# A graph network on one core: the linear part's norm in closed form, fused masks, first buckets and prefix ahead of it, a row of ones by ScalarE

## The diff under test

In `linear`, the squared norm of the Moebius sum is taken as (x2 + 2xy + y2) / den in place of a sum over the products of the coefficients; the constant 1 is added in later operations (`y2p` holds y2 + 1), and the root is asked for before AC and BC are worked out. In the artanh, the polynomial is divided by its leading coefficient, and each comparison with SMALL is one operation with the product behind it. `bucket_edges` of groups 0 and 1 and `prefix` of group 0, with a PSUM bank of its own, stand ahead of `linear(0)`. The row of ones in HT is written by ScalarE, ahead of its copies into HT, and not by GpSimd; the counts of constants waited for go down by one.

```diff
@@ -215,7 +216,12 @@
         def bank(n):
             return PS[:, 512 * n:512 * n + 512]
 
-        prefix_ps = bank(0)[:, 0:GT * EB].rearrange("p (t b) -> p t b", b=EB)
+        prefix_ps, first_prefix_ps = (bank(n)[:, 0:GT * EB].rearrange("p (t b) -> p t b", b=EB) for n in (0, 5))
+
+        def prefix_of(g):
+
+            return first_prefix_ps if isinstance(g, int) and g == 0 else prefix_ps
+
         slots_ps = bank(1)[:, 0:FIELDS * EB].rearrange("p (f b) -> p f b", b=EB)
         agg_ps = bank(2)[:, 0:W]
         row_t_ps = bank(3)[0:2 * EB, 0:NS]
...
@@ -549,10 +555,8 @@
             pool.affine_select(out=before[:, :], in_=before[:, :], compare_op=ALU.not_equal, fill=OWN,
                                base=0, pattern=[[-1, 128]], channel_multiplier=1).then_inc(consts_set, 1)
             pool.wait_ge(consts_set, 13)
-            pool.memset(HT[F:F + 1, :, :], 1.0).then_inc(consts_set, 1)
+            pool.memset(ZQ[:, :], 0.0).then_inc(consts_set, 1)
             pool.wait_ge(consts_set, 14)
-            pool.memset(ZQ[:, :], 0.0).then_inc(consts_set, 1)
-            pool.wait_ge(consts_set, 15)
 
             pool.wait_ge(src_cast, 1)
             pool.tensor_scalar(u[1], u[0], -float(NB // 2), 1.0 / NB, ALU.add, ALU.mult).then_inc(src_step, 1)
...
@@ -734,7 +738,8 @@
 
             squares_of_norm()
             square(C[:, :, :], A[:, :, :])
-            sc.wait_ge(consts_set, 15)
+            sc.wait_ge(consts_set, 14)
+            nc.scalar.activation(HT[F:F + 1, :, :], ones[0:1, 0:PN].unsqueeze(1).broadcast_to([1, NB, PN]), ACT.Copy)
             copy_ht(0)
             sc.wait_ge(rest_set, 1)
             nc.scalar.activation(fieldT[:, :, 3, :], twice(u[3]), ACT.Copy).then_inc(w_second, 1)
...
@@ -925,7 +930,7 @@
             def linear(l):
 
                 y = yb[P_, l, :].unsqueeze(1).broadcast_to([PN, NB, F])
-                y2 = y2s[P_, l:l + 1]
+                y2, y2_and_1 = y2s[P_, l:l + 1], y2p[P_, l:l + 1]
                 tt(row(T), row(S), row(S), ALU.mult)
                 ve.wait_ge(mu_ps, l + 1)
                 ask_square()
...
@@ -947,39 +952,34 @@
                 tt(row(T), row(T), row(S), ALU.mult)
 
                 tt(row(SS), row(NX), row(NX), ALU.mult)
-                tt(row(T3), row(T), row(Z), ALU.mult)
-                ts(row(T3), row(T3), 2.0, ALU.mult, 1.0, ALU.add)
+                link(ve.scalar_tensor_tensor(row(T3), row(T), 2.0, row(Z), ALU.mult, ALU.mult))
                 link(ve.scalar_tensor_tensor(row(T1), row(SS), y2, row(T3), ALU.mult, ALU.add))
-                ts(row(T1), row(T1), MIN_NORM, ALU.max)
+                ts(row(T1), row(T1), 1.0, ALU.add, MIN_NORM, ALU.max)
                 link(ve.reciprocal(row(T1), row(T1)))
-                link(ve.scalar_tensor_tensor(row(AC), row(T3), y2, row(T), ALU.add, ALU.mult))
+
+                link(ve.scalar_tensor_tensor(row(T2), row(T3), y2, row(SS), ALU.add, ALU.add))
+                tt(row(T2), row(T2), row(T1), ALU.mult)
+                post(ve.tensor_scalar(a_, row(T2), MIN_NORM, None, ALU.max))
+                link(ve.scalar_tensor_tensor(row(AC), row(T3), y2_and_1, row(T), ALU.add, ALU.mult))
                 ts(row(BC), row(SS), -1.0, ALU.mult, 1.0, ALU.add)
                 tt(both(AC), both(AC), each(T1), ALU.mult)
-
-                tt(both(T1), both(AC), both(Q_), ALU.mult)
-                link(ve.scalar_tensor_tensor(row(T1), row(T2), 2.0, row(T1), ALU.mult, ALU.add))
-                tt(row(T1), row(T1), row(AC), ALU.mult)
-                tt(row(T2), row(BC), row(BC), ALU.mult)
-                link(ve.scalar_tensor_tensor(row(T2), row(T2), y2, row(T1), ALU.mult, ALU.add))
-
-                ask(ve.tensor_scalar(a_, row(T2), MIN_NORM, None, ALU.max))
+                take()
                 ts(row(NX), s_, MAXNORM, ALU.min)
                 ts(row(T2), row(NX), -1.0, ALU.mult, 1.0, ALU.add)
                 link(ve.reciprocal(row(T2), row(T2)))
                 link(ve.reciprocal(row(T1), s_))
                 post(ve.scalar_tensor_tensor(a_, row(NX), 1.0, row(T2), ALU.add, ALU.mult))
                 tt(row(T3), row(NX), row(NX), ALU.mult)
-                ts(row(ATN), row(T3), ARTANH[0], ALU.mult)
-                for c in ARTANH[1:]:
-                    link(ve.scalar_tensor_tensor(row(ATN), row(ATN), c, row(T3), ALU.add, ALU.mult))
-                link(ve.scalar_tensor_tensor(row(ATN), row(ATN), 1.0, row(NX), ALU.add, ALU.mult))
-                ts(row(T2), row(NX), SMALL, ALU.is_lt)
-                tt(row(ATN), row(ATN), row(T2), ALU.mult)
-                ts(row(T2), row(NX), SMALL, ALU.is_ge, 0.5, ALU.mult)
+                lead = ARTANH[0]
+                link(ve.scalar_tensor_tensor(row(ATN), row(T3), ARTANH[1] / lead, row(T3), ALU.add, ALU.mult))
+                for c in ARTANH[2:]:
+                    link(ve.scalar_tensor_tensor(row(ATN), row(ATN), c / lead, row(T3), ALU.add, ALU.mult))
+                link(ve.scalar_tensor_tensor(row(ATN), row(ATN), 1.0 / lead, row(NX), ALU.add, ALU.mult))
+                link(ve.scalar_tensor_tensor(row(ATN), row(NX), SMALL, row(ATN), ALU.is_lt, ALU.mult))
                 take()
-                tt(row(T2), row(T2), s_, ALU.mult)
-                tt(row(ATN), row(ATN), row(T2), ALU.add)
-                tt(row(ATN), row(ATN), row(T1), ALU.mult)
+                link(ve.scalar_tensor_tensor(row(T2), row(NX), SMALL, s_, ALU.is_ge, ALU.mult))
+                link(ve.scalar_tensor_tensor(row(ATN), row(T2), 0.5 / lead, row(ATN), ALU.mult, ALU.add))
+                link(ve.scalar_tensor_tensor(row(ATN), row(ATN), lead, row(T1), ALU.mult, ALU.mult))
                 tt(both(AC), both(AC), each(ATN), ALU.mult)
                 for b in PIECES:
                     tt(A[:, b, :], MU[:, b, :], wide(row(AC), b), ALU.mult)
...
@@ -1046,6 +1046,7 @@
             tt(yb[P_, :, :], yb[P_, :, :], rows[P_, T, 0:2].unsqueeze(2).broadcast_to([PN, 2, F]), ALU.mult)
             tt(ysq[P_, :, :], yb[P_, :, :], yb[P_, :, :], ALU.mult)
             link(ve.tensor_reduce(y2s[P_, :], ysq[P_, :, :], X, ALU.add))
+            ts(y2p[P_, :], y2s[P_, :], 1.0, ALU.add)
 
             ve.wait_ge(primed, 1)
             ve.wait_ge(fields_set, 2)
...
@@ -1075,7 +1076,7 @@
 
                 ve.wait_ge(prefix_done, nth(g))
                 with nc.allow_low_precision(reason="a rank below 256 is exact"):
-                    nc.vector.tensor_reduce(rankT[:, bass.ds(g * GTP, GT)], prefix_ps, X, ALU.max).then_inc(rank_set, 1)
+                    nc.vector.tensor_reduce(rankT[:, bass.ds(g * GTP, GT)], prefix_of(g), X, ALU.max).then_inc(rank_set, 1)
 
             def rank_onehots(g, k):
                 ve.wait_ge(slots_done, nth(g - 2))
...
@@ -1126,8 +1127,6 @@
                     slot_sources(g, k)
                     slot_weights(g, k)
 
-                bucket_edges(0, 0)
-                bucket_edges(1, 1)
                 rank_edges(0)
                 edge_fields(0, 0)
                 rank_onehots(0, 0)
...
@@ -1261,6 +1260,8 @@
                     tanh_scale(row(T), row(NX), row(SS))
                     tt(row(S), row(S), row(T), ALU.mult)
 
+            bucket_edges(0, 0)
+            bucket_edges(1, 1)
             for l in range(2):
                 linear(l)
                 if l == 0:
...
@@ -1443,10 +1444,10 @@
 
                 pe.wait_ge(bucket_set, nth(g))
                 pe.wait_ge(rank_set, nth(g - 1))
-                mm(prefix_ps, before[:, :], BK[k], start=True, stop=False)
-                mm(prefix_ps, minus, onesb[0:1, 0:EB].unsqueeze(1).broadcast_to([1, GT, EB]), start=False, stop=False)
+                mm(prefix_of(g), before[:, :], BK[k], start=True, stop=False)
+                mm(prefix_of(g), minus, onesb[0:1, 0:EB].unsqueeze(1).broadcast_to([1, GT, EB]), start=False, stop=False)
                 for d in range(1, GT):
-                    last = mm(prefix_ps[:, d:GT, :], onesb[:, :], BK[k][:, 0:GT - d, :], start=False,
+                    last = mm(prefix_of(g)[:, d:GT, :], onesb[:, :], BK[k][:, 0:GT - d, :], start=False,
                               stop=(d == GT - 1))
                 last.then_inc(prefix_done, 1)
...
@@ -1531,11 +1532,11 @@
                                       start=(t == 0), stop=(t == GT - 1))
                         last.then_inc(any_sum[i], 1)
 
+            prefix(0, 0)
             for l in range(2):
                 if l == 0:
                     fast = in_order(pe, 0)
                     with pe.If(fast == 1):
-                        prefix(0, 0)
                         prefix(1, 1)
                         fill_slots(0, 0)
                         slot_rows(0, 0)
```

More of the change, by code:

```diff
@@ L127, in gnn_kernel @@
         y2s = sb("y2s", [128, 2])
+        y2p = sb("y2p", [128, 2])
         first_of = sb("first_of", [128, 1])
@@ L400, in _ @@
             sp.dma_start(W2_sb[:, :], W2[:, :]).then_inc(weights_in, 16)
-            sp.wait_ge(consts_set, 15)
+            sp.wait_ge(consts_set, 14)
```

(4 more changed lines are left out.)

## The program it belongs to

```python
def proj(x, c):
    maxnorm = (1.0 - PROJ_EPS) / jnp.sqrt(c)
    n = _norm(x)
    return jnp.where(n > maxnorm, x / n * maxnorm, x)
def logmap0(p, c):
    sc = jnp.sqrt(c)
    n = _norm(p)
    return _artanh(sc * n) * p / (sc * n)
def mobius_add(x, y, c):
    x2 = jnp.sum(x * x, -1, keepdims=True)
    y2 = jnp.sum(y * y, -1, keepdims=True)
    xy = jnp.sum(x * y, -1, keepdims=True)
    num = (1.0 + 2.0 * c * xy + c * y2) * x + (1.0 - c * x2) * y
    den = 1.0 + 2.0 * c * xy + c * c * x2 * y2
    return num / jnp.clip(den, MIN_NORM)
def hyp_linear(x, W, b, c):
    res = proj(mobius_matvec(W, x, c), c)
    hyp_b = proj(expmap0(b.reshape(1, -1), c), c)
    return proj(mobius_add(res, hyp_b, c), c)
def hyp_agg(x, src, dst, w, c, n_nodes):
    xt = logmap0(x, c)
    msg = xt[src] * w[:, None]
    agg = jax.ops.segment_sum(msg, dst, num_segments=n_nodes)
    return proj(expmap0(agg, c), c)
def hgnn_layer(x, W, b, src, dst, w, c_in, c_out, n_nodes):
    h = hyp_linear(x, W, b, c_in)
    h = hyp_agg(h, src, dst, w, c_in, n_nodes)
    return hyp_act(h, c_in, c_out)
...
h = jnp.maximum(_layernorm(x, axis=-1), 0.0)
x = x + _L0_gnn_ref(h, edge_index, edge_weight, ...)   # two hgnn_layers
h = jnp.maximum(_layernorm(x, axis=-1), 0.0)
x = x + _L1_gnn_ref(h, edge_index, ...)                # relu(edge features @ W1 + b1) @ W2 + b2, mean per node
```

## Where the time went without the edit

| | |
|---|---|
| time, median of 3 runs | 1174.49 us (1174.16 to 1177.11) |
| profiled execution, its own time and span | 1179.44 us, 1177.6 us |
| busy TensorE, VectorE (DVE), ScalarE (ACT), GpSimd (POOL) | 1032.8, 1044.3, 716.7, 698.6 us |
| linear(0): first to last operation on VectorE | 37.68 to 59.78 us |
| first bucket, first rank | 60.19 us, 64.76 us |
| linear(1): from its first product to its last sum | 499.45 us to about 520 us |

### Its profile

How to read it: one execution, slowest core, us unless ns; L and a number is a source line. 1 busy time by engine, 2 the same in 40 slices (tenths; PEclk the granted TensorE clock), 3 DMA queues, 4 the chain that set the end, 5 groups by cost and what they waited for, 6 DMA issues and landing times.

```text
span 1177.6 us, 53896 instructions
## 1 busy us (share of the span) xinstructions
PE 1032.8 (88%) x21722; PEld 953.7 (81%) x21722; DVE 1044.3 (89%) x1393; ACT 716.7 (61%) x1977; POOL 698.6 (59%) x334
## 2 busy tenths in 40 slices
PE   3079999999999999637997699999999999999998
PEld 2058888888888888637997579999999999999997
DVE  8879999999999999684664798999999999999995
ACT  5348988888888888510002565555556556556663
POOL 7005788888888888100000356777777777777774
PEclk9569999999999999759998789999999999999999
DMA  2002323222222222678950444444444444444450
GB/s 82 0 34 97 127 102 121 107 115 107 115 111 112 111 112 113 257 298 321 409 210 31 148 125 159 157 158 155 159 162 161 158 152 158 156 160 162 162 162 29
DMA packets 44878, 169.98 MB, mean 144 GB/s; under 512 B 19441, under 2 KB 19767, under 8 KB 44828
## 3 DMA queue, kind: packets, MB, share of 16 engines
q1 hardware_dynamic: 44827, 169.28, 39.9%
HBM read 121.11 MB, written 48.14 MB: 144 GB/s over the span
## 4 chain that ended last, share of the span: by engine, by line
PE 62%; DVE 17%; ACT 12%; issue 6%; POOL 1%; DVEq 1%; ACTq 0%; POOLq 0%
PE PS L1617 18%; PE PS L1619 12%; ACT arena L694 8%; PE PS L1632 8%; PE PS L1487 8%; PE PS L1470 5%; PE PS L1637 3%; DVE arena L1106 3%; PE PS L1449 3%; DVE arena L1083 2%; DVE arena L1091 2%; DVE arena L1069 1%; DVE arena L1078 1%; PE PS L1518 1%; DVE rows L884 1%
## 5 line engine op out<-in xcount | busy, mean ns | idle before, releaser
L625 POOL TENSOR_TENSOR arena<-arena 128x512 bf16<-128x512 f32 x240 | 342.0, 1442 | 142.0 <-ACT arena L821 142.0
L598 POOL TENSOR_TENSOR aggTw<-aggTw,arena 128x72 f32 x48 | 318.3, 6631 | 133.4 <-ACT arena L705 133.4
L1617 PE MATMUL PS<-arena 125*128 125x128 bf16 x3600 | 344.1, 219 | 1.4 <-DVE HTw L1316 0.3
L821 ACT ACTIVATE arena<-arena 128x512 bf16<-128x512 f32 x240 | 150.7, 628 | 186.3 <-DVE arena L1333 186.3
L1617 PEld LDWEIGHTS PS<-arena 125*128 125x128 bf16 x3600 | 250.1, 97 | 7.9 <-issue 5.3
L694 ACT ACTIVATE arena<-arena 128x72 bf16<-128x72 bf16 x864 | 217.2, 341 | 4.2 <-DVE arena L1091 2.0
L1487 PE MATMUL PS<-arena,A 125*64 125x72 f32 x4800 | 180.6, 231 | 25.5 <-DVE A L987 21.7
L1487 PEld LDWEIGHTS PS<-arena,A 125*64 125x64 f32 x4800 | 166.0, 139 | 32.4 <-issue 24.3
L1333 DVE SCALAR_TENSOR_TENSOR arena<-PS,arena 128x512 f32<-128x512 f32 x240 | 159.4, 680 | 28.7 <-ACT arena L828 28.7
L828 ACT ACTIVATE arena<-PS 128x512 bf16<-128x512 f32 (+2 forms) x336 | 171.7, 545 | 2.2 <-PE PS L1619 2.1
L1619 PE MATMUL PS<-arena 108*128 108x128 bf16 x1200 | 167.2, 220 | 0.0
(11 more groups left out here) (199 smaller groups left out, 1493.4 us busy)
## 6 DMA issues: line engine op xcount, KB each, us to landing
adjacency<-arena SPq DMA_DIRECT2D x48, 900.0 KB, 3.7
arena<-adjacency SPq DMA_DIRECT2D x46, 900.0 KB, 7.8
Bw<-slot_rows SPq DMA_DIRECT2D x48, 800.0 KB, 4.1
Cw<-slot_rows SPq DMA_DIRECT2D x48, 700.0 KB, 4.4
arena<-q_table SPq DMA_DIRECT2D x144, 18.0 KB
q_table<-arena SPq DMA_DIRECT2D x6, 336.0 KB
slot_rows<-slot_row SPq DMA_DIRECT2D x49, 13.0 KB
x_sb<-in_x SPq DMA_DIRECT2D x1, 700.0 KB
```

Source lines behind the costliest of these rows:

```text
L598: nc.gpsimd.tensor_tensor(win, win, taken[k], ALU.add).then_inc(added, 1)
L625: nc.gpsimd.tensor_tensor(H3[k][:, at_b, 2, :], Hs[k][:, 4 * q:4 * q + 4, :], H3[k][:, at_b, 1, :], ALU.subtract).then_inc(s_low_set, 1)
L821: nc.scalar.activation(H3[k][:, at_b, 1, :], Hs[k][:, 4 * q:4 * q + 4, :], ACT.Copy).then_inc(s_mid_set, 1)
L1617: mm(ps, OTs[k][:, b, :], P3[:, b, part, :], start=(part == 0), stop=False)
```

## Measured

New time over old: 0.9953, so close to no change.

| | before | after |
|---|---|---|
| time, median of 8 runs each | 1174.33 us (1172.14 to 1177.11) | 1169.23 us (1167.19 to 1172.55) |
| ratio, with its 95% interval | | 0.9953 (0.9936 to 0.9969) |
| profiled execution, its own time and span | 1179.44 us, 1177.6 us | 1172.55 us, 1170.8 us |
| busy TensorE, VectorE, ScalarE, GpSimd | 1032.8, 1044.3, 716.7, 698.6 us | 1032.1, 1041.3, 719.5, 705.9 us |

The kernel is faster by about 5 us, 0.5%.

What follows compares the result with a forecast made beforehand. DVE was taken to bound the touched stretch, with TensorE waiting. Start +1.2, y2p +0.2, linear parts -3.5, prefix -3.8 and clock +1.0 summed to -4.9 us, 1169.6 us, range 1165.8 to 1173.6.

Steps and rivals of the forecast that it cites:

- the clock term: TensorE at 60 to 100 us: with prefix(0) gone, other work runs at the 1.2 GHz level, +1.0 us.
- Prefix under the linear part: First bucket to first rank: 4.57 us, mostly TensorE, now run under the linear part; net -3.8 us with the bucket operations.
- The two bucket operations: Ahead of the first linear part: they stay on DVE and add 0.75 us.
- Linear parts: Fewer DVE steps and a hidden wait for ScalarE save 1.75 us per part, twice on the path, together -3.5 us.
- its three steps: Artanh in the linear part: it loses three DVE steps, counted at 0.21 us each.
- The stretch up to the root: Linear part before the square root: fifteen DVE steps become eleven, and the 0.29 us wait for ScalarE is hidden.
- Start: Before the first linear part: row of ones +1.2 us net, y2p +0.2, bucket operations +0.75.
- The row of ones: Start: about 3.0 us on ScalarE ahead of the HT copies, less 1.8 for an earlier layer norm; net +1.2 us.

Runs made afterwards that it cites:

- before, second: The kernel before, unchanged, run once more for a second trace: 1174.3 us against 1174.8 of its other runs, ratio 1.0002.
- after, second: The changed kernel, unchanged, run once more for a second trace: 1168.92 us against 1174.8 of before, ratio 0.9951.

## Review

### Why the prediction was right

The prediction was 1169.6 us; 1169.2 were measured. The main cause is as forecast: VectorE's chain became shorter. The first prefix, 4.64 us mostly of TensorE, left it, and each of the two linear parts lost 1.91 us. Against that stand 1.33 us for the row of ones and 0.80 for the operations put ahead. The pass behind runs on a full VectorE, so the lead at the second rank is still there at the second linear part (4.66 and 4.67 us between the first traces, 2.63 and 2.60 between the second). That the sum came so close is in part luck: one step of the start was wrong, and the clock term differs from execution to execution by more than its forecast size.

The window from 100 to 440 us, before and after (stretch, length, busy us of TensorE, its weight loads, VectorE, ScalarE and GpSimd, granted clock, DMA share, GB/s):

```profile
100.00:440.00 340.00, 316.11 (x6538) 274.72 (x6534) 340.00 (x366) 301.08 (x1102) 282.67 (x40) 1.00 0.28 113
100.00:440.00 340.00, 315.22 (x6535) 273.81 (x6532) 340.00 (x364) 299.99 (x1096) 289.99 (x41) 1.00 0.27 110
```

Two traces of each kernel (us from the start; "stops" are TensorE's idle times in the second layer in which it waited for nothing that the profile shows):

| | before | before, second | after | after, second |
|---|---|---|---|---|
| profiled execution | 1179.44 | 1173.3 | 1172.55 | 1170.05 |
| first operation of linear part 0 | 37.68 | 37.37 | 39.81 | 39.51 |
| its last sum begins | 59.02 | 58.72 | 59.24 | 58.93 |
| first rank | 64.76 | 64.46 | 60.34 | 60.03 |
| second rank | 69.63 | 67.53 | 64.97 | 64.90 |
| linear part 1: first product | 499.45 | 497.28 | 494.78 | 494.68 |
| its last sum begins | 520.43 | 518.28 | 513.85 | 513.75 |
| stops in the second layer | 6.06 | 4.69 | 5.95 | 4.58 |
| last sum of the output begins | 1174.58 | 1168.53 | 1167.80 | 1165.30 |

- **Prefix under the linear part: forecast -4.57, measured -4.64.** From the last sum of linear part 0 to the first rank it is 1.10 us (60.34 - 59.24) and was 5.74. The two bucket operations that start the prefix took 0.60 us ahead of the linear part, forecast 0.75. With only the buckets and the prefix moved ahead the kernel took 1172.45 us against 1175.17, ratio 0.9974 (0.9961 to 0.9987).
- **Linear parts: forecast -1.75 each, measured -1.91 (-1.93 between the second traces).** Part 0: 59.24 - 39.81 = 19.43 against 21.34 us. Part 1: 19.07 against 20.98. The forecast counted seven operations fewer at 0.21 us and one wait of 0.29 hidden, 1.76 us. The artanh gave its three steps, 0.62 us. The stretch up to the root gave 1.29 and not 1.13: an operation that only posts its result lets the next one start 0.09 us behind it, which the count of steps at 0.21 had left out. With the new arithmetic alone the kernel took 1172.23 us against 1175.17, ratio 0.9973 (0.996 to 0.9986), and each part lost 1.93 us.
- **Start: forecast +2.15 with y2p and buckets, measured +2.13 and +2.14; the size is right, a step in it was wrong.** The row of ones was to cost 1.2 us net: 3.0 us on ScalarE, less 1.8 us by which the layer norm begins earlier without GpSimd's memset. The row took 2.82 us. The layer norm begins 0.76 us earlier between the first traces (6.97 against 7.73) and 1.11 between the second (6.62 against 7.73), since x lands only then. The square behind it begins 1.58 us earlier between the first traces (18.69 against 20.27) but only 0.38 between the second (18.40 against 18.78). Most of the 1.58 is not the change's doing, as the layer norm's last pass took 3.68 us in one trace of before and 2.29 in the other. In that other trace ScalarE had 1.02 us of idle time ahead of its answer that the chain waits for, and in the changed kernel the row uses it up. ScalarE's answer came 1.33 us later in both pairs (30.89 against 29.56, 30.60 against 29.27), by different sums; that this lies near 1.2 is luck. With the row set by GpSimd again, all else as changed, the linear part began at 38.39 us, 1.42 earlier, where two traces of one kernel differ by 0.31: of the three parts of the change this one costs time. Over whole runs 1.4 us is too little to be seen (ratio to before 0.9946, 0.9927 to 0.9964).

The second trace of before, VectorE and ScalarE, at the end of the layer norm and at the answer:

```profile
16.31 2.29 DVE L922 SCALAR_TENSOR_TENSOR A<-A,rows 125x1024 f32<-125x1024 f32 x2
...
18.78 1.54 ACT L668 ACTIVATE Cw<-A 125x1600 f32<-125x1600 f32 x1 [2.86 <-DVEq L864]
...
29.27 0.23 ACT L656 ACTIVATE ans<-arg 125x25 f32<-125x25 f32 x1 [1.02 <-DVE arg L891]
```

- **TensorE's clock: forecast +1.0, measured -0.24 between the first traces and +1.80 between the second.** The forecast was that other work runs at the 1.2 GHz level once the first prefix is gone from there. One pair of traces shows it and the other does not, so the term is no steady one. The two prefixes used to follow each other. In the second trace of before the first ran at 1.2 GHz (16 matmuls in 3.13 us) and the second, after a gap of 0.81 us, at 2.4 GHz (1.69 us); in the first trace both took 3.13. The granted clock was 0.58 at 60 to 66 us and 1.00 at 66 to 72 in the second trace, 0.50 and 0.62 in the first. In the changed kernel TensorE is idle for 17.34 us before the second prefix, and its 16 matmuls took 2.89 and 3.13 us. So the first-to-second rank takes 4.63 and 4.87 us after, and took 4.87 or 3.07 before. The lead at the second rank is 4.66 us between the first traces and 2.63 between the second.
- **To the end.** The lead at the last sum of linear part 1 is 6.58 us between the first traces and 4.53 between the second; the forecast sum of -4.9 lies between. At the last sum of the output it is 6.78 and 3.23. The stretch between the two takes 654.15 and 650.25 us before, 653.95 and 651.55 after. A kernel differs from itself there by 3.90 and 2.40 us, more than the kernels differ in either pair (0.20 and 1.30); 1.37 us of it in each kernel are TensorE's stops, and the cause of the rest is open. So no steady loss of the lead is shown, and one of about 1 us is not excluded.

How often the second prefix of before runs at the upper level was seen in two traces of before and one with the new arithmetic alone (there at the lower); its share over all runs stays open. The timed difference, -5.1 us in the first comparison and -5.9 in the second, lies between the leads of the two pairs and doesn't settle it.

### What to carry to other kernels

Where one engine's chain stands alone, look for work of another engine that only stands behind it in program order; it costs the chain just its own trigger (here 0.6 us for two bucket operations against 4.64 us won). Look too at what ran right behind the moved work: the second prefix's 16 matmuls took 1.69 us in one of three traces in which they followed the first prefix, and 2.89 to 3.13 us in all five in which they stood alone. Post a request to another engine before the work that doesn't need the answer, and count steps with their overlap. Work taken from an engine that idles and put on another is not free because that one idles too: look at what stands behind it in its queue, and at who runs beside it.

### What the runs showed that was not expected

**TensorE stops in the second layer.** Two or three times at about 523 to 548 us TensorE stops for 0.2 to 3.2 us within a row of matmuls. The changed kernel's critical chain, first trace:

```profile
534.22 1.83 issue
536.05 0.28 PE PS L1519 x11
...
538.37 1.65 PE PS L1488 x48
540.02 1.92 issue
```

In eight traces of six kernels they sum to 3.1 to 6.1 us, with no order by kernel, and are a part of the spread of the runs. In the first trace of the changed kernel the DMA queues move 9 packets of instructions from 500 to 560 us beside 18.38 MB of data, and none from 560 to 600 us, where no stop is over 0.1 us. The Trainium skill, "Runtime: NRT & Kernel Launch", section "Instruction fetch mechanics", says that an engine's sequencer fetches its next page of instructions over a DMA queue of its own, and that a taken branch to a page that isn't there waits for that fetch. In this trace the packets and the stops fall together. In six of the other seven traces one or two instruction packets come from 560 to 600 us as well, without a stop over 0.1 us, so a packet alone makes no stop; that a stop waits for one was not tried.

**VectorE and GpSimd beside each other.** Two VectorE operations on 128x1 took 2.74 us beside a GpSimd memset of 2.70 us, and 0.46 us in the changed kernel beside one of 0.42. The Trainium skill, "SBUF — State Buffer", section "SBUF: two separate sides", has it that GpSimd and VectorE share a pair of ports as an exclusive lock: of a GpSimd operation and a VectorE operation in a two-port mode (or, where GpSimd's reads SBUF, with two inputs there), the one that starts first holds the pair for its whole instruction and the other waits. The trace agrees in these places, where VectorE's operations end as the memsets do (7.48 and 7.45 us, 5.19 and 5.17); whether VectorE ran in such a mode no row shows.

With the row of ones as ScalarE's first operation the linear part began at 39.73 us, no sooner than 39.81, though ScalarE was done 3 us earlier. GpSimd's five index operations took 12.55 us in place of 11.12, VectorE waited 1.90 us for them, and its request to ScalarE ended at 30.78 us, as another memset of GpSimd did (30.75).
